# Packing the latent products of a decoder layer's cross attention into six TensorE steps a pair, with ScalarE copying the middle query tile

## The diff under test

The latent product takes three steps for each head in place of four. Tiles 0 and 2 are multiplied as before, tile 2 in two instructions. Of the middle tile each head owns 64 rows: ScalarE copies them twice out of PSUM, so that the upper half of a tile of 128 rows meets the cosine and the lower half the sine, and VectorE multiplies these copies in place (two instructions). A pair thus has four more ScalarE copies of 64 x 512 and five VectorE products in place of three. The middle query tile is made first (order 1, 0, 2), except in the first pair of a group (order 0, 2, 1). The copies of pair p+1 stand on ScalarE behind the exponentials of pair p. The folded weights are packed to match, without zeros.

```diff
-PROD_N = QT
+PROD_N = 5
+PROD_OF = {0: 1, 2: 3}
+def query_order(p):
+    return (1, 0, 2) if p else (0, 2, 1)
...
-        n_mat = sb("n_mat", [P, HP, 2, 4, DC])
+        n_mat = sb("n_mat", [P, HP, 2, QT, DC])
...
+            def spread_middle(g, p):
+                n = g * HP + p
+                act.wait_ge(*s.at("pe_qb", n * QT + query_order(p).index(1) + 1))
+                act.wait_ge(*s.at("pe_qp", n))
+                if p == 0 and g:
+                    act.wait_ge(*s.at("pe_w2", (g - 1) * MT + PROD_TILES))
+                for hd in range(2):
+                    for c in range(2):
+                        nc.scalar.activation(prod[c * SEQ:(c + 1) * SEQ, 1, hd, :],
+                                             q_ps[1][hd * SEQ:(hd + 1) * SEQ, :], ACT.Copy).then_inc(s["act_mid"], 1)
...
                 for c in range(2):
-                    evict(n_mat[:, p, c, 0:4:3, :], src[:, 0:4:3, :], "prep2_out")
-                    for b, rows in ((1, slice(0, SEQ)), (2, slice(SEQ, P))):
-                        evict(n_mat[rows, p, c, b, :], src[rows, b, :], "prep2_out")
+                    half = slice(c * SEQ, (c + 1) * SEQ)
+                    evict(n_mat[:, p, :, c, :], src[:, 0:2, :], "prep2_out")
+                    evict(n_mat[half, p, :, 2, :], src[half, 2:4, :], "prep2_out")
...
                     pair_exp(g, p)
                     if p % 2:
                         pair_at(g, p - 1)
+                    if p + 1 < HP:
+                        spread_middle(g, p + 1)
... products (VectorE)
-                for t in range(QT):
-                    dve.wait_ge(*s.at("pe_qb", n * QT + t + 1))
-                    tab = rope_q[:, :, t, :].unsqueeze(2)
-                    V.tensor_tensor(prod[:, t, :, :].rearrange("p c (b s) -> p c b s", b=NB),
-                                    src.to_broadcast([P, 2, NB, SEQ]), tab.to_broadcast([P, 2, NB, SEQ]),
-                                    ALU.mult).then_inc(s["prod_done"], 1)
+                def turn(src, t, c, half):
+                    dst = prod[:, t, c, :].rearrange("p c (b s) -> p c b s", b=NB)
+                    tab = rope_q[:, c, t, :].unsqueeze(2).to_broadcast([P, half, NB, SEQ])
+                    V.tensor_tensor(dst, src if src is not None else dst, tab, ALU.mult).then_inc(s["prod_done"], 1)
+                for t, c, half in ((0, slice(0, 2), 2), (2, slice(0, 1), 1), (2, slice(1, 2), 1)):
+                    dve.wait_ge(*s.at("pe_qb", n * QT + query_order(p).index(t) + 1))
+                    turn(src.to_broadcast([P, half, NB, SEQ]), t, c, half)
+                for hd in range(2):
+                    dve.wait_ge(*s.at("act_mid", n * 4 + 2 * hd + 2))
+                    turn(None, 1, slice(hd, hd + 1), 1)
... query (TensorE)
-                for t in range(QT):
+                for t in query_order(p):
                     if p:
-                        pe.wait_ge(*s.at("prod_done", (n - 1) * PROD_N + t + 1))
+                        if t == 1:
+                            pe.wait_ge(*s.at("act_mid", n * 4))
+                        else:
+                            pe.wait_ge(*s.at("prod_done", (n - 1) * PROD_N + PROD_OF[t]))
... latent_query (TensorE)
-                todo = [(t, c) for t in range(2) for c in range(2)]
-                for i_, (t, c) in enumerate(todo):
-                    if c == 0:
-                        pe.wait_ge(*s.at("prod_done", n * PROD_N + t + 2))
+                for i_ in range(QT):
+                    pe.wait_ge(*s.at("prod_done", n * PROD_N + (2, 3, 5)[i_]))
                     for hd in range(2):
-                        blk, tile = (t, t) if hd == 0 else (2 + t, 1 + t)
-                        last = mm(r2[hd * DC:(hd + 1) * DC, :], n_mat[:, p, c, blk, :], prod[:, tile, c, :],
-                                  start=i_ == 0, stop=i_ == len(todo) - 1)
+                        tile, c = (2 * hd, i_) if i_ < 2 else (1, hd)
+                        last = mm(r2[hd * DC:(hd + 1) * DC, :], n_mat[:, p, hd, i_, :], prod[:, tile, c, :],
+                                  start=i_ == 0, stop=i_ == QT - 1)
...
```

More of the change, by code:

```diff
@@ L315, in build @@
             tail pe_yt pe_x2t act_hq
-            kv pe_kv act_kb pe_qb prod_done pe_qp act_qp pe_sc softmax act_ex pool_at pe_at act_at pe_ctx
+            kv pe_kv act_kb pe_qb act_mid prod_done pe_qp act_qp pe_sc softmax act_ex pool_at pe_at act_at pe_ctx
             act_ctx pe_wo x2_ready pe_x3t act_x3t pe_logit act_ge gate pe_comb act_comb pe_hu pe_g act_tf
@@ L486, in _ @@
                     (da[:, :, :, 0:GT:SEQ], 0.0),
-                    (n_mat[:, :, :, 1:3, :], 0.0),
                     (comb[:, :, :], 0.0)]):
@@ L491, in _ @@
             nc.gpsimd.memset(comb[:, :, E:E + 1], 0.5).then_inc(s["mem_set"], 1)
-            pool.wait_ge(*s.at("mem_set", 8))
+            pool.wait_ge(*s.at("mem_set", 7))
             def rstd(k, g):
@@ L743, in _ @@
             act.wait_ge(*s.at("conv_scaled", 2))
-            act.wait_ge(*s.at("mem_set", 8))
+            act.wait_ge(*s.at("mem_set", 7))
             for k in range(KD):
@@ L855, in body @@
                     init_y(g + 1)
+                spread_middle(g, 0)
                 for p in range(HP):
@@ L1222, in _ @@
             dve.wait_ge(*s.at("conv_scaled", 2))
-            dve.wait_ge(*s.at("mem_set", 8))
+            dve.wait_ge(*s.at("mem_set", 7))
             front_conv(0)
@@ L1643, in fold_pair @@
                 if p >= 2:
-                    pe.wait_ge(*s.at("prep2_out", (p - 1) * 6))
+                    pe.wait_ge(*s.at("prep2_out", (p - 1) * 4))
                 for c in range(2):
@@ L1647, in fold_pair @@
                     wqr = wqr_in[rows, 2 * p:2 * p + 2, :].rearrange("p h q -> p (h q)")
[L1648 to L1652, removed]
+                    b = bank[3 + 2 * c + p % 2]
+                    for hd, tile in ((0, 0), (1, 2)):
+                        mm(b[:, hd * DC:(hd + 1) * DC], wqr[:, tile * P:(tile + 1) * P], wkr_in[rows, 2 * p + hd, :],
+                           start=hd == 0, stop=False, skip_group_check=True)
+                    for hd in range(2):
+                        cols = slice(P + hd * DC, P + (hd + 1) * DC)
+                        last = mm(b[c * SEQ:(c + 1) * SEQ, (2 + hd) * DC:(3 + hd) * DC], wqr[:, cols],
+                                  wkr_in[rows, 2 * p + hd, :], start=False, stop=hd == 1, skip_group_check=True)
                 last.then_inc(s["pe_prep2"], 1)
@@ L1693, in _ @@
             pe.wait_ge(*s.at("gate_split", 2))
-            pe.wait_ge(*s.at("prep2_out", HP * 6))
+            pe.wait_ge(*s.at("prep2_out", HP * 4))
             pe.wait_ge(*s.at("prep3_out", HP))
@@ L1808, in constants @@
     sin_t = (sin_q[:, (j + half) % DQ] * np.where(j < half, 1.0, -1.0)).T
-    rope_q = np.stack([cos_q[:, j].T, sin_t]).reshape(2, QT, P, SEQ).transpose(2, 0, 1, 3)
+    rope_q = np.stack([cos_q[:, j].T, sin_t]).reshape(2, QT, P, SEQ).transpose(2, 0, 1, 3).copy()
+    middle = rope_q[:, :, 1].copy()
+    for hd in range(2):
+        for c in range(2):
+            rope_q[c * SEQ:(c + 1) * SEQ, hd, 1] = middle[hd * SEQ:(hd + 1) * SEQ, c]
     sign = np.where(np.arange(DC) < DC // 2, -1.0, 1.0)
```

## The program it belongs to

```python
q_hk = (hidden_q @ Wq.T).reshape(Bv, Sv, H, K)              # H = 16 heads, K = 128
q_big = jnp.einsum('bshk,hkq->bshq', q_hk, w_kc_q)          # 192 per head
q_big = _apply_rope(q_big, sin_q[None, :, None, :], cos_q[None, :, None, :])
kv_r = _apply_rope(kv_c, sin_k[None], cos_k[None])          # 64 wide
q_r = jnp.einsum('bshq,hqr->bhsr', q_big, W_qr)
k_r = jnp.einsum('bld,hdr->bhlr', kv_r, W_kr)
scores = jnp.einsum('bhsr,bhlr->bhsl', q_r, k_r)
attn = jax.nn.softmax(scores, axis=-1)
ctx_c = jnp.einsum('bhsl,bld->bhsd', attn, kv_r)
ctx_lat = jnp.einsum('bhsd,hkd->bhsk', ctx_c, w_kc_kv)
```

## The kernel as it stood

| what | before |
|---|---|
| median of 3 runs | 1043.83 us |
| the profiled execution | 1041.65 us, span 1039.6 us |
| TensorE matmul busy | 861.2 us (83%) |
| VectorE busy | 777.1 us (75%) |
| ScalarE busy | 424.0 us (41%) |
| GpSimd busy | 318.6 us (31%) |
| latent products on TensorE (L1459) | 512 records, 121.0 us |
| rotary products on VectorE (L1142) | 96 instructions, 115.8 us, 1222 ns each |
| mean granted TensorE clock | 0.904 of full speed |

### Profiler output for the unedited kernel

The page is one execution under the profiler, slowest core; times in us unless marked ns, Lnnn a source line. Parts: engine busy times, 40 slices in busy tenths (PEclk is TensorE's granted clock), DMA queues, the critical chain, the costliest instruction groups (busy, mean ns, idle before and its releaser), DMA issues.

```text
span 1039.6 us, 11960 instructions
## 1 busy us (share of the span) xinstructions
PE 861.2 (83%) x4156; PEld 600.3 (58%) x4156; DVE 777.1 (75%) x1026; ACT 424.0 (41%) x1135; POOL 318.6 (31%) x194
## 2 busy tenths in 40 slices
PE   2368876899977869799966869999887798998898
PEld 1254345465665647365655657565765585666786
DVE  3799997898879995898979896789679943342432
ACT  3656673355723224356713224345323222442221
POOL 4033330123342572132342572223244720011122
PEclk9679855899997899899987899999979989999899
DMA  9036921111102323311103223411013232210241
GB/s 278 25 152 236 371 111 31 61 62 51 41 1 78 97 74 132 91 61 51 41 1 96 78 74 112 122 61 62 0 51 109 90 112 90 83 44 18 82 146 62
DMA packets 43995, 91.99 MB, mean 88 GB/s; under 512 B 8032, under 2 KB 19552, under 8 KB 43328
## 3 DMA queue, kind: packets, MB, share of 16 engines
q1 hardware_dynamic: 43936, 91.23, 27.1%
HBM read 76.02 MB, written 15.20 MB: 88 GB/s over the span
## 4 chain that ended last, share of the span: by engine, by line
PE 39%; DVE 14%; issue 3%; ACT 2%; POOL 2%; DVEq 0%; POOLq 0%; ACTq 0%
PE bank L1327 15%; PE bank L1459 8%; PE bank L1585 5%; DVE h L1086 3%; PE bank L1508 3%; PE bank L1472 2%; PE bank L1497 2%; DVE v L1075 1%; PE bank L1525 1%; DVE da L1080 1%; PE bank L1564 1%; DVE region L1169 1%; POOL y L533 1%; DVE v L1082 1%; ACT region L593 1%
## 5 line engine op out<-in xcount | busy, mean ns | idle before, releaser
L1327 PE MATMUL bank<-x_hi,w_hl 128*128 128x512 f32 x752 | 270.7, 423 | 23.6 <-DVE region L1170 12.1
L533 POOL TENSOR_TENSOR y<-y,h 128x1024 f32<-128x1024 f32 x62 | 153.3, 2473 | 200.6 <-DVE h L1086 199.9
L1327 PEld LDWEIGHTS bank<-x_hi,w_hl 128*128 128x128 f32 x752 | 147.0, 196 | 64.6 <-issue 34.0
L1327 PE MATMUL bank<-x_lo,w_hl 128*128 128x512 f32 x376 | 151.6, 403 | 0.0
L1086 DVE TENSOR_TENSOR_SCAN h<-da,v 128x1024 f32<-128x1024 f32 x64 | 146.7, 2292 | 2.2
L593 ACT ACTIVATE region<-bank 128x512 f32<-128x512 f32 x116 | 69.0, 597 | 187.1 <-PE bank L1459 127.1
L546 POOL TENSOR_TENSOR region<-region 128x512 f32<-128x512 f32 x52 | 86.9, 1672 | 181.5 <-ACT region L593 148.6
L1142 DVE TENSOR_TENSOR region<-bank,rope_q 128x1024 f32<-128x1024 f32 x96 | 115.8, 1222 | 27.3 <-PE bank L1327 24.1
L1459 PE MATMUL bank<-region,n_mat 128*64 128x512 f32 x512 | 121.0, 616 | 15.2 <-DVE x L1256 10.2
L733 ACT ACTIVATE region<-bank 128x512 f32<-128x512 f32 x52 | 31.0, 597 | 174.6 <-PE bank L1327 161.4
L1585 PE MATMUL bank<-w,region 128*128 128x256 f32 x416 | 101.4, 392 | 0.0
(11 more groups left out here) (182 smaller groups left out, 1264.3 us busy)
## 6 DMA issues: line engine op xcount, KB each, us to landing
w_hl<-w_split SPq DMA_DIRECT2D x52, 512.0 KB, 4.0
w_hl<-w_split SPq DMA_DIRECT2D x32, 768.0 KB, 4.3
w<-in_w SPq DMA_DIRECT2D x52, 128.0 KB, 2.5
w_split<-w_hl SPq DMA_DIRECT2D x8, 768.0 KB, 3.2
x<-in_w SPq DMA_DIRECT2D x13, 256.0 KB, 10.3
x_raw<-in_x SPq DMA_DIRECT2D x4, 512.0 KB, 5.1
region<-in_wq SPq DMA_DIRECT2D x1, 2048.0 KB, 11.7
w_split<-x_hi SPq DMA_DIRECT2D x4, 512.0 KB, 4.8
```

The costliest lines, as they stand in the source:

```text
L533: nc.gpsimd.tensor_tensor(y[:, :, :], y[:, :, :], h[:, n % SLOTS], ALU.add).then_inc(s["y_add"], 1)
L1327: last = mm(b, l, r, start=i_ == 0, stop=i_ == len(pairs) - 1)
```

## Measured

The edit cost 2.6% of the run time.

The changed kernel takes 1069.63 us (median of 4 runs, 1066.39 to 1072.70) against 1042.90 us before (4 runs, 1041.95 to 1043.98): a ratio of 1.0256, 95% interval 1.0213 to 1.0299, so 26.7 us slower. The profiled execution took 1072.7 us, with a span of 1070.8 us. Executions of the kernel before on the chips of the later runs spread from 1034.28 to 1049.14 us (leaving out one of 1050.20 in the slower state), so what follows leans on stretches inside the traces, each taken from one profiled execution of its kernel.

What follows compares the result with a forecast made beforehand. TensorE's 10.88 us a pair was to give way to a VectorE loop through ScalarE's copies, 12.37 us on average: 1.5 us more in 21 pairs, 31 us, less some 5 for group 0, so 26 slower: 1070 us, between 1050 and 1088.

Steps and rivals of the forecast that it cites:

- the loop through the copies and the unit: Attention pairs with a state-space unit: VectorE waits for copies behind the exponentials before the unit; 12.37 us average against 10.88.
- an extra eviction: After odd pairs, a ScalarE eviction of 0.64 us ahead of the four copies, making the pair 12.69 us.
- The pace of before: Group 2 of the kernel before: 10.88 us from one latent product to the next, set by TensorE.
- 1.49: Pairs with a unit: the loop adds about 1.5 us in each of 21 pairs, 31 us.
- 5 us off for group 0: Group 0: idle time on VectorE absorbs some 5 us of the loss, leaving 26 us slower.
- the 0.90 us gained in each pair: Latent product on TensorE: a quarter removed; in group 3 the wait for copies roughly cancels it, odd pairs losing a little.
- most of the 29 us: Strongest other side: short copies or idle VectorE keep TensorE the limit, saving most of 29 us, about 1022 us; faster 0.12.

## Afterwards

### Why the time came out as forecast, and where the reasons did not

**The main cause.** The change is slower because the middle query tile now goes over ScalarE, and both the wait for the copies and the copies' own time are paid in the attention. From the first to the last softmax maxima the four groups took 313.4 us before and 339.2 us after, 25.8 us more, and two versions in between split that. The packed product with no copies and no waits took 307.3 us there (1032.79 us in all): 6.1 us gained. With the copies put back but no wait of VectorE for them it was 322.3 us (1053.27 us): 15.0 us for ScalarE's time. With the wait as well, 339.2 us (1069.63 us): 16.9 us for the wait.

| us against the step before | group 0 | group 1 | group 2 | group 3 | sum |
|---|---|---|---|---|---|
| packing, copies left out | -1.5 | -1.6 | -0.7 | -2.4 | -6.1 |
| ScalarE's copies, unwaited for | +6.6 | +6.6 | +1.9 | 0.0 | +15.0 |
| VectorE's wait for them | +4.6 | +4.8 | +7.5 | 0.0 | +16.9 |

The split holds for this order of steps. Put on the kernel before, with nobody reading them, four such copies a pair cost 12.2 us in the four groups, not 15.0.

**Right: the loop through the copies and the unit.** The prediction summed maxima, exponentials, four copies, half a product and the state-space unit to 12.05 us a pair, or 12.69 behind an extra eviction. In group 2 the changed kernel shows 12.13 and 12.60 us in such pairs (the longest, 12.71, is the one behind the pair without a unit). The sum held because the unit cannot start before VectorE's last product, and this not before the copies. Two small errors cancel in it: the copies took 2.46 us in place of 2.56, and about 0.1 us of inverse sums was left out. The pace of before was read from a single pair, 10.88 us; the steps with a unit in group 2 averaged 11.08, so each lost 1.31 us and not 1.49.

**Wrong: that this loop alone is the price in all three groups with units.** It explains group 2, where the wait is 7.5 of 8.65 us. In groups 0 and 1 ScalarE also works on the front of the group after next, and its own time weighs as much: 6.6 of 9.7 us lost in the order of the table, 6.0 and 4.5 as unread copies on the kernel before, against 4.6 to 4.8 for the wait. The prediction counted the copies only as a link in a chain, never as a load on ScalarE's queue. In the kernel with the unread copies the eviction of the latent query stood behind decays and front work; in one pair of group 1 TensorE waited 2.39 us for it.

**Wrong: 5 us off for group 0, because VectorE had idle time there.** Group 0 lost 9.73 us, exactly as much as group 1 (82.44 to 92.17 and 82.42 to 92.15). It had no slack of its own: before, VectorE was busy for 74.30 us of its stretch, and for 74.28 us of group 1's.

**Wrong in sign: group 3.** The prediction let the 0.90 us gained in each pair and a wait for the copies cancel, with a small loss behind the odd pairs, where an eviction stands ahead of the copies. The group gained 2.35 us (73.17 to 70.82), all of it in three steps from maxima to maxima, those from pairs 2, 4 and 6 to the next, which fell from 10.93 to 10.12 us; those from odd pairs on stayed (10.19 and 10.22 on average). What cancelled the gain in these was not the copies, as the timelines of group 3 show, first of the kernel before (L1459 is the latent product, L1142 the product of a query tile),

```profile
881.46 3.65 PE L1459 MATMUL bank<-region,n_mat 128*64 128x512 f32 x16
881.46 1.23 DVE L1142 TENSOR_TENSOR region<-bank,rope_q 128x1024 f32<-128x1024 f32 x1 [0.15 <-PE bank L1327]
```

then of the changed one (L1487 and L1163 are the same two, L721 the copies, L1354 the query tiles, L1525 the context products):

```profile
914.28 2.60 DVE L1163 TENSOR_TENSOR region<-bank,rope_q 128x1024 f32<-128x1024 f32 x3 [2.72 <-PE bank L1354]
914.41 2.46 ACT L721 ACTIVATE region<-bank 64x512 f32<-64x512 f32 x4
...
916.42 2.80 PE L1487 MATMUL bank<-region,n_mat 128*64 128x512 f32 x12 [0.87 <-DVE region L1163]
916.79 1.28 DVE L1163 TENSOR_TENSOR region<-region,rope_q 128x512 f32<-128x512 f32 x2
...
925.22 1.06 PE L1525 MATMUL bank<-at_t,bd 128*128 128x128 f32 x8
926.26 2.80 PE L1487 MATMUL bank<-region,n_mat 128*64 128x512 f32 x12
```

The latent product needs 2.80 us in place of 3.65. Before, its first two steps used query tiles 0 and 1 only, so it started while VectorE was still multiplying the last tile. In the changed kernel the first step already needs half of the last query tile (tile 2). In the first of these pairs TensorE has nothing else to do meanwhile and waits 0.87 us: the gain is given back on the spot, to a wait that came with the new order. In the second, eight context matmuls of 1.06 us stand in that place, and the gain stays. No run tried another order. The copies were in time in both: VectorE started late, as it waited for a query tile anyway (2.72 us in the first), the copies ran beside its first products, and it shows no wait for them in this group.

**Right that TensorE set the pace, wrong that most of the 29 us would be kept where the copies cost nothing.** The prediction took a quarter of the latent product, 0.90 us a pair, for what the packing can give. With the copies and their waits taken out the kernel gained 11.9 us in all (1044.72 to 1032.79), and 6.1 us of it in the four stretches, though TensorE's busy time there fell by 22.4 us (307.89 to 285.44). Group 2 shows where the rest went, in the stages view (stretch, length, then busy us and records of TensorE, its weight loads, VectorE, ScalarE and GpSimd, the granted clock, the DMA share and GB/s): first the kernel before, then the packed one without copies.

```profile
655.68:731.06 75.38, 74.33 (x436) 45.79 (x435) 65.20 (x65) 35.51 (x143) 21.64 (x13) 1.00 0.21 68
...
654.36:729.04 74.68, 69.64 (x414) 44.31 (x413) 65.29 (x79) 35.33 (x143) 21.62 (x13) 1.00 0.22 72
```

TensorE filled 74.33 of 75.38 us before; then it stood idle for 5 us, and the stretch shrank by 0.7. VectorE was the next limit there: in the last two pairs of that stretch (from 709 us on) the chain that ended last runs over its products, units and scans alone, where before it ran over TensorE.

**The total.** The forecast was 1070 us and the time 1069.63, but that it came so close is in part luck. For the groups 0 to 3 the prediction's sum has 5.4, 10.4, 10.4 and 0 us (1.49 in each of seven pairs, 5 off for group 0); the stretches gave 9.7, 9.7, 8.7 and -2.4. The slack of group 0 that did not exist and ScalarE's time that was left out stand against a wait that cost 4.6 to 4.8 us in groups 0 and 1 where the loop was charged at 10.4, and against the gain in group 3. The start of the profiled execution, 6.4 us later at the first maxima of group 0, was not in the prediction either. Part of it recurs in the kernel before with only the four unread copies (203.67 against 199.64 us), whose preparation is that of before, so it cannot be laid to the change by these runs; this stays open.

### What to carry to other kernels

Before work goes to an engine that is idle more than half of the time (ScalarE was busy for 41% of the span), read its queue at the place of the new work: what stands behind it there, and who waits for that. Shorter work on the engine that sets the pace gains only up to the next limit, and only if no new wait comes with it; a version with the new costs left out (here 1032.79 us) tells at once how much there is to pay with. The Trainium skill, page "Perfetto Trace Analysis", section "Identifying the Most-Contended Engine", takes occupancy as the measure of contention for VectorE, but for TensorE the matmul throughput achieved and the share of weight loads, not the matmul busy share. In group 2 before, VectorE was busy for 86% of the stretch and the weight loads for 61%; that a quarter less work in the latent product gained only 0.7 us there agrees with it, although TensorE's matmuls filled 74.33 of 75.38 us.

### What the runs showed of the hardware that was not expected

A short wait of TensorE cost more than its length. In the kernel before with four unread ScalarE copies a pair, TensorE waited 2.39 us in one pair of group 1 for the eviction of the latent query, and the sixteen score records behind the wait took 1.97 us; in pairs without such a wait they take 1.09. The stages view of that kernel (columns as above) has the clock beside it.

```profile
500.00:510.00 10.00, 10.00 (x62) 6.55 (x62) 9.29 (x10) 6.64 (x24) 3.45 (x2) 1.00 0.12 35
514.20:516.20 2.00, 1.98 (x17) 1.65 (x17) 1.09 (x1) 0.46 (x1) 0.83 (x1) 0.50 0.03 8
516.00:526.00 10.00, 10.00 (x47) 6.03 (x45) 8.03 (x10) 8.54 (x25) 2.78 (x2) 0.94 0.17 52
```

Before the wait the granted clock is 1.00, the 2.4 GHz level; after it it is 0.50, the 1.2 GHz level, and over 516 to 526 us it is 0.94 on average. The packed kernel with the copies but without the wait for them shows the same: a wait of 2.90 us, then 1.97 us for the scores at 0.50. The scores ended some 3.3 us late for an eviction that held them up by 2.39 (1.97 less 1.09 is 0.88 more). The step to the next maxima grew by only 0.5 us (11.65 to 12.14), because VectorE's scan ran until 515.29 anyway.
